# The second layer's nine tap products in pairs over neighbouring PSUM banks, with the last sum on VectorE and the statistics on ScalarE

**Profiler page.** One profiled execution on the slowest core, in us unless ns is written; L12 is line 12 of the kernel. 1 busy time (PEld: TensorE's weight loads), 2 busy tenths in 40 slices (PEclk: granted clock), 3 DMA queues, 4 the chain that ended last, 5 costly groups with the idle time before them and its releaser, 6 DMA issues.

```text
span 2382.6 us, 23949 instructions; the slowest of 8 cores (2377.3 to 2382.6 us)
## 1 busy us (share of the span) xinstructions
PE 1800.5 (76%) x6990; PEld 820.7 (34%) x6990; DVE 2219.6 (93%) x2218; ACT 1416.8 (59%) x2337; POOL 2028.6 (85%) x658
## 2 busy tenths in 40 slices
PE   4577777677777767777776777777479999799888
PEld 1122222222222222222222222222135555598776
DVE  4799999999999999999999999999979999799866
ACT  1666776777677777666777776676532222365433
POOL 1599999999999999999999999999959899665465
PEclk9788888888888888888888888888799999899999
DMA  5777776677777666777766677776610000000001
GB/s 166 122 116 108 116 120 100 102 114 120 107 112 125 99 102 114 118 108 115 121 101 101 110 122 108 111 126 101 105 42 1 0 0 1 1 13 13 12 27 45
DMA packets 121570, 205.31 MB, mean 86 GB/s; under 512 B 21728, under 2 KB 27104, under 8 KB 120544
## 3 DMA queue, kind: packets, MB, share of 16 engines
q1 hardware_dynamic: 120960, 203.18, 51.8%
q10 hardware_dynamic: 480, 0.60, 0.2%
HBM read 12.86 MB, written 4.19 MB: 7 GB/s over the span
## 4 chain that ended last, share of the span: by engine, by line
POOL 25%; issue 16%; PE 15%; DVE 15%; ACT 13%; SPq 9%; DMA 6%; ACTq 0%; POOLq 0%; DVEq 0%
PE bank L445 15%; POOL arena L1121 14%; SPq L372 9%; DVE arena L1309 5%; POOL over L1140 5%; DMA arena<-arena 5%; ACT bank L803 3%; DVE arena L1321 3%; POOL over L1143 3%; DVE v_part L1451 2%; ACT L882 1%; POOL over L1146 1%; ACT bank L885 1%; ACT arena L897 1%; ACT L808 1%
## 5 line engine op out<-in xcount | busy, mean ns | idle before, releaser
L1309 DVE TENSOR_TENSOR_SCAN arena<-bank,state,arena 128x512 f32<-128x512 f32 x1024 | 1224.9, 1259 | 3.3 <-ACT bank L803 2.0
L1121 POOL TENSOR_TENSOR arena<-arena 128x2048 f32<-128x2048 f32 x254 | 1145.0, 4538 | 3.1 <-DMA arena<-arena 3.1
L803 ACT ACTIVATE bank<-arena,small 128x512 f32<-128x512 f32 x1024 | 699.5, 688 | 417.6 <-DVE arena L1309 413.5
L445 PE MATMUL bank<-arena,w_early 128*128 128x512 f32 x960 | 544.3, 691 | 60.6 <-ACT arena L860 37.1
L1131 POOL TENSOR_TENSOR arena<-arena 128x2048 f32<-128x2048 f32 x96 | 433.9, 4519 | 85.8 <-ACT state L789 85.8
L445 PE MATMUL bank<-arena,w_c 128*128 128x512 f32 x704 | 394.2, 695 | 120.8 <-DVE arena L1329 120.3
L445 PE MATMUL bank<-arena,small 128*32 128x512 f32 x2048 | 294.2, 670 | 216.6 <-DVE arena L1321 207.5
L1321 DVE TENSOR_TENSOR arena<-arena,bank 128x2048 f32<-128x2048 f32 x159 | 359.8, 2263 | 14.3 <-PE bank L445 14.2
L445 PEld LDWEIGHTS bank<-arena,w_early 128*128 128x128 f32 x960 | 196.8, 220 | 415.9 <-issue 371.1
L445 PEld LDWEIGHTS bank<-arena,w_c 128*128 128x128 f32 x704 | 154.1, 224 | 316.2 <-issue 163.2
L445 PE MATMUL bank<-v_part,w_hl 128*128 128x256 f32 x1728 | 226.4, 291 | 13.9 <-DVE v_part L1451 13.7
(11 more groups left out here) (148 smaller groups left out, 1903.3 us busy)
## 6 DMA issues: line engine op xcount, KB each, us to landing
arena<-arena SPq DMA_DIRECT2D x512, 256.0 KB, 4.7
arena<-arena SPq DMA_DIRECT2D x764, 64.0 KB, 4.0
xres<-in_x SPq DMA_DIRECT2D x7, 1024.0 KB, 16.7
out<-arena SPq DMA_DIRECT2D x16, 256.0 KB, 2.0
arena<-over SPq DMA_DIRECT2D x32, 64.0 KB
arena<-in_w SPq DMA_DIRECT2D x2, 576.0 KB, 5.5
xres<-in_x SPq DMA_DIRECT2D x2, 512.0 KB, 25.0
arena<-in_conv_rows SPq DMA_DIRECT2D x1, 512.0 KB, 25.6
```

The lines of the kernel that those rows point to most:

```text
L445: return pe.matmul(dst, lhs, rhs, start=start, stop=stop)
L803: act.activation(da_ps[i % DA_BANKS][:, :], delta_rep[h][:, d, :], ACT.Exp, scale=a_neg[:, QUADS * k + d:QUADS * k + d + 1]).then_inc(S["d ...
L1121: pool.tensor_tensor(chain[q % X_BUFS], du_rep[h], b_sb[g].unsqueeze(1).broadcast_to([C, QUADS, T]), ALU.mult).then_inc(S["drive_ready"], 1)
L1309: dve.tensor_tensor_scan(x, da_ps[i % DA_BANKS][:, :], x, state[:, QUADS * k + d:QUADS * k + d + 1], ALU.mult, ALU.add).then_inc(S["scan_r ...
```

**Starting point.**

| | before |
|---|---|
| median of 3 runs | 2384.11 us (2383.74 to 2451.59) |
| the profiled execution's own time | 2384.42 us |
| its span, slowest of 8 cores | 2382.6 us |
| layer 1's tap products, first and last start | 1767.7 and 2043.6 us |
| busy in 1900 to 1950 us, of 50: PE, VectorE, ScalarE, GpSimd | 49.03, 48.15, 13.90, 49.06 us |
| granted clock there | 1.00 |
| L1422 product, mean of one | 680 ns |
| L1395 update, L1389 rest, L1383 low columns, L1198 statistics | 740, 757, 679, 681 ns |

**Computes.**

```python
# layer 0 (Mamba block) has run; x is [4, 128, 128, 128]
x = x + _L1_conv_ref(_gn(x), w_kg, b_kg, w_pw, b_pw)      # the layer of this change
x = x + _L2_conv_ref(_gn(x), ...)                          # 3x3 convolution with a gate
x = x + _L3_conv_ref(_gn(x), ...)                          # 3x3 convolution and 16 x 16 Fourier modes

def _L1_conv_ref(x, w_kg, b_kg, w_pw, b_pw):
    G, K = 4, 3
    kernel = conv(x, w_kg, 3x3, pad 1, groups=G) + b_kg    # 36 maps: 9 taps for each of 4 groups
    kernel = kernel.reshape(b, G, K * K, h, w)
    patches = stack([xp[:, :, i:i + h, j:j + w] for i in range(K) for j in range(K)])
    out = (patches * kernel[:, :, None]).sum(axis=3)       # 9 products per channel and pixel, summed
    return conv(out, w_pw, 1x1, groups=G) + b_pw

def _gn(v, G=32, eps=1e-5):                                # mean and variance over 4 channels x all pixels
    return (v - m) / sqrt(s + eps)
```

**Change tried.** VectorE multiplies two taps with one instruction: the eight banks become one PSUM tensor, the source is a view whose outer step is the distance of two taps in the window, and the four banks become two slots of two (SLOTS). A tile has five product instructions, four of two taps and one of the ninth. TensorE spreads two taps per signal. GpSimd's last sum of 512 elements is gone: its third sum writes both halves into pair_sum, VectorE adds one half to the ninth tap (add_last, two tiles later), and pointwise multiplies that sum and the other half. pointwise moves from one tile to two tiles later, to one place between the spreads; the two steps of the kernel maps are put at other places too. The statistics of layer 1 are no longer taken by VectorE's bn_stats: the update yields the tile's sum, and ScalarE squares the tile with a running sum (keep_squares1, three tiles later); the norm after the layer goes by moments(), as the one before it does.

```diff
 RING = 2
-BC_BANKS = 4
+SLOTS = 2
+TAP_PAIRS = (0, 2, 4, 6, 8)
+TAP_OPS = len(TAP_PAIRS)
 SMALL = 128 + DS
...
 TURN_LAG, DFT_LAG, TURNED_LAG, KEEP_LAG = 1, 2, 3, 4
-BY_COLUMNS_AT, LOW_AT, JOIN_AT, REST_AT = (4, 5, 6), 0, (1, 3), 6
 PADW = W + 2
...
             w_parts.append([outer[:, 0], outer[:, 2], mid[:, 0:3, :], mid[:, 3:6, :]])
+        pair_sum = [v.rearrange("p (k t) -> p k t", k=2) for v in (dft_flat[:, 2048:2048 + 2 * T], out_both)]
         dft_wt = dft_flat.rearrange("p (f c) -> p f c", f=2 * MODES)
...
         mid2 = take(ROWS * PAIRS).rearrange("p (r j) -> p r j", r=ROWS)
+        col_kept, kern_kept = take(T), take(T)
         o_t = take(T).rearrange("p (j k) -> p j k", j=4)
...
-        bank = [ctx.enter_context(nc.psum_tensor(f"bank{k}", [C, T], F32)) for k in range(8)]
+        psum = ctx.enter_context(nc.psum_tensor("psum", [C, 8 * T], F32))
+        bank = [psum[:, T * k:T * (k + 1)] for k in range(8)]
         work0, work1 = bank[0], bank[1]
...
                 pe.wait_ge(S["mv_ready"], s)
-                if layer == 1:
+                if layer in (1, 2):
                     mm(work0[:, 0:2], groupmat, totals).then_inc(S["gmean_ps"], 1)
...
                 pe.wait_ge(S["x1_upd"], t + 1)
-                mm(bank[p][:, :], w_pw[:, :], prods[p][:, TAPS - 1, :], stop=False)
-                pe.wait_ge(S["sump_ready"], t + 1)
-                mm(bank[p][:, :], w_pw[:, :], prods[p][:, 0, :], start=False).then_inc(S["pw_ready"], 1)
+                pe.wait_ge(S["tail_sum"], t + 1)
+                mm(bank[p], w_pw[:, :], prods[p][:, TAPS - 1, :], stop=False)
+                mm(bank[p], w_pw[:, :], pair_sum[p][:, 1, :], start=False).then_inc(S["pw_ready"], 1)
+            def pointwise_taps(t, p, j):
+                for k in range(TAP_PAIRS[j], min(TAP_PAIRS[j] + 2, TAPS)):
+                    pointwise_tap(t, p, k)
...
                     pe.wait_ge(S["x1_upd"], t + 1)
-                pe.wait_ge(S["prod1_ready"], TAPS * t + k + 1 + BC_BANKS)
+                pe.wait_ge(S["prod1_ready"], TAP_OPS * t + k // 2 + 1 + SLOTS)
                 m = mm(bank[p][:, :], w_pw[:, :], prods[p][:, k, :], start=(k == 0), stop=(k == TAPS - 1))
...
+            def spread_taps(t, p, j):
+                k, g = TAP_PAIRS[j], TAP_OPS * t + j
+                pe.wait_ge(S["prod1_ready"], g + 1)
+                for i in range(k, min(k + 2, TAPS)):
+                    m = mm(bank[4 + 2 * (g % SLOTS) + i - k], tap_sel[:, i, :], hl[p][:, :])
+                m.then_inc(S["bc_ready"], 1)
             def tile1(t, p, seen, left):
-                for k in range(TAPS):
-                    if k == 0:
-                        pe.wait_ge(S["kl_ready"], t + 1)
-                    pe.wait_ge(S["prod1_ready"], TAPS * t + k + 1)
-                    mm(bank[4 + (TAPS * t + k) % BC_BANKS][:, :], tap_sel[:, k, :], hl[p][:, :]).then_inc(S["bc_ready"], 1)
-                    if not left and k >= BC_BANKS:
-                        pointwise_tap(t, p, k - BC_BANKS)
-                    if left and k in JOIN_AT:
-                        join_columns(t + 1, JOIN_AT.index(k))
-                    if left == 2 and k in BY_COLUMNS_AT:
-                        by_columns(t + 2, BY_COLUMNS_AT.index(k))
-                if seen:
-                    pointwise(t - 1, 1 - p)
+                pe.wait_ge(S["kl_ready"], t + 1)
+                spread_taps(t, p, 0)
+                if left:
+                    join_columns(t + 1, 0)
+                spread_taps(t, p, 1)
+                if left:
+                    join_columns(t + 1, 1)
+                    spread_taps(t, p, 2)
+                if seen == 2:
+                    pointwise(t - 2, p)
+                if not left:
+                    spread_taps(t, p, 2)
+                spread_taps(t, p, 3)
+                if left == 2:
+                    by_columns(t + 2, 0)
+                if not left:
+                    pointwise_taps(t, p, 0)
+                spread_taps(t, p, 4)
+                if left == 2:
+                    by_columns(t + 2, 1)
+                    by_columns(t + 2, 2)
             tiles(tile1)
-            for k in range(TAPS - BC_BANKS, TAPS):
-                pointwise_tap(TILES - 1, 1, k)
+            for j in (1, 2, 3):
+                pointwise_taps(TILES - 1, 1, j)
+            pointwise(TILES - 2, 0)
+            pointwise_taps(TILES - 1, 1, 4)
...
                 s = layer + 1
-                if layer == 1:
+                if layer in (1, 2):
                     act.wait_ge(S["gvar_ready"], s)
...
                 else:
-                    act.wait_ge(S["gvar_ps"], s if layer == 0 else s - 1)
+                    act.wait_ge(S["gvar_ps"], s if layer == 0 else s - 2)
                     act.activation(glog, gvar_ps, ACT.Ln, bias=eps_gn).then_inc(S["glog_ready"], 1)
...
+            squares = [dft_flat[:, lo:lo + T] for lo in (3072, 3584)]
+            def keep_squares1(t):
+                act.wait_ge(S["x1_upd"], t + 1 + RING)
+                if t == 0:
+                    act.wait_ge(S["neg_ready"], 4)
+                    act.wait_ge(S["mv_ready"], 2)
+                if t >= 2:
+                    act.wait_ge(S["stats_done"], 2 * TILES + t - 1)
+                act.activation(squares[t % 2], px(t), ACT.Square, bias=neg_mean,
+                               accum_out=tile_sums[:, 1, t:t + 1]).then_inc(S["stats_done"], 1)
...
                     high_kernels(t + 1, 1 - p)
+                if t >= 3:
+                    keep_squares1(t - 3)
                 if left == 2:
...
             tiles(tile1)
+            keep_squares1(TILES - 3)
...
             act.wait_ge(S["w_mixed"], 3)
-            act.wait_ge(S["bc_ready"], TAPS * TILES)
+            act.wait_ge(S["bc_ready"], TAP_OPS * TILES)
             round_weights(w_parts[0])
+            for t in range(TILES - 2, TILES):
+                keep_squares1(t)
             group_norm(2)
...
                 for half in range(2):
-                    pool.wait_ge(S["prod1_ready"], TAPS * t + 4 * (half + 1) + BC_BANKS)
+                    pool.wait_ge(S["prod1_ready"], TAP_OPS * t + 2 * (half + 1) + SLOTS)
                     lo = 4 * half
...
                                        ALU.add).then_inc(S["addp_done"], 1)
-                pool.wait_ge(S["addp_done"], 3 * t + 2)
-                pool.tensor_tensor(pr[:, 0:2, :], pr[:, 0:2, :], pr[:, 4:6, :],
-                                   ALU.add).then_inc(S["addp_done"], 1)
-                pool.wait_ge(S["addp_done"], 3 * t + 3)
-                pool.tensor_tensor(pr[:, 0, :], pr[:, 0, :], pr[:, 1, :], ALU.add).then_inc(S["sump_ready"], 1)
+                pool.wait_ge(S["addp_done"], 2 * t + 2)
+                if t >= 2:
+                    pool.wait_ge(S["pw_ready"], t - 1)
+                pool.tensor_tensor(pair_sum[p], pr[:, 0:2, :], pr[:, 4:6, :], ALU.add).then_inc(S["sump_ready"], 1)
             tiles(tile1, TILES - 1)
...
-            def moments():
+            def moments(s):
                 dve.tensor_reduce(totals, tile_sums[:, :, :], mybir.AxisListType.X, ALU.add).then_inc(S["mv_ready"], 1)
-                dve.wait_ge(S["gmean_ps"], 2)
-                dve.wait_ge(S["neg_ready"], 2)
+                dve.wait_ge(S["gmean_ps"], s)
+                dve.wait_ge(S["neg_ready"], 2 * s - 2)
                 dve.tensor_scalar(dmean, work0[:, 0:1], (H * W) ** -0.5, shift_scaled, ALU.mult,
                                   ALU.add).then_inc(S["gmean_ready"], 1)
-                dve.wait_ge(S["gmean_ready"], 3)
+                dve.wait_ge(S["gmean_ready"], 2 * s - 1)
                 dve.scalar_tensor_tensor(out=gvar, in0=dmean, scalar=dmean, in1=work0[:, 1:2], op0=ALU.mult,
...
                 dve.tensor_scalar(gmean, work0[:, 0:1], 1.0 / (H * W), None, ALU.mult).then_inc(S["gmean_ready"], 1)
-                scale_shift(2)
+                scale_shift(s)
...
                 dve.memset(spare, 0.0)
-                if layer == 1:
-                    return moments()
+                if layer in (1, 2):
+                    return moments(s)
                 dve.bn_aggr(mv, stats[:, :, :].rearrange("p t s -> p (t s)")).then_inc(S["mv_ready"], 1)
...
+            def shift_by_mean():
+                dve.tensor_scalar(neg_mean, gmean, -1.0, None, ALU.mult).then_inc(S["neg_ready"], 1)
+                dve.tensor_scalar(shift_scaled, gmean, -float((H * W) ** 0.5), None, ALU.mult).then_inc(S["neg_ready"], 1)
             group_norm(0)
-            dve.tensor_scalar(neg_mean, gmean, -1.0, None, ALU.mult).then_inc(S["neg_ready"], 1)
-            dve.tensor_scalar(shift_scaled, gmean, -float((H * W) ** 0.5), None, ALU.mult).then_inc(S["neg_ready"], 1)
+            shift_by_mean()
...
+            def by_taps(t, p, j):
+                k, g = TAP_PAIRS[j], TAP_OPS * t + j
+                if t >= 2 and k == 8:
+                    dve.wait_ge(S["pw_ready"], t - 1)
+                if t >= 2 and k == 0:
```

(71 more changed lines are left out.)

**Forecast.** GpSimd set the pace at 8.4 us a tile; afterwards VectorE's 7.7 plus waits of 0.85, 0.5 and 0.2 make about 9.25 us, 0.75 more. Over some 30 tiles 22 us, less a few at the norm: plus 16, 2400 us (2368 to 2420).

**After the run.** The edit cost 1.3% of the run time.

| | before | after |
|---|---|---|
| lowest run | 2383.74 us | 2414.14 us |
| span of one and the same core (core 0) | 2379.5 us | 2407.4 us |
| one tile of layer 1 in the steady loop | 8.50 us | 9.34 us |
| VectorE's product instructions of layer 1 | 288 of 680 ns | 128 of 1218 ns and 32 of 686 ns |
| GpSimd busy in 1900 to 1950 us (core 0) | 49.06 us | 38.36 us |

The ratio of the times is 1.0126, with a 95% interval from 1.0097 to 1.0156: slower by 1.3%.

The account below looks back on a forecast made before the run.

Parts of the forecast that it names:

- The two costs that were named: Layer 1's tile loop: VectorE's last sum waits about 0.85 us for GpSimd; TensorE's larger lumps cost about 0.5 and 0.2 us.
- GpSimd falls from 8.4 to 7.1 us a tile and stops setting the pace: Layer 1's tile loop: GpSimd drops its 1.28 us sum and keeps three sums, 7.1 us instead of 8.4.
- A product of two taps takes a spacing of 1.14 us instead of twice 0.6: VectorE's products in layer 1: each pair saves 0.06 us, four pairs some 0.25 us per tile.
- VectorE's own work is 7.7 us a tile: Layer 1's tile loop: pairs save some 0.25 us, statistics 0.6, the new sum adds 0.6, leaving about 7.7 us.
- The last sum waits about 0.85 us for GpSimd: VectorE's new last sum, both operands in SBUF, waits about 0.85 us per tile while GpSimd's second and third sums run.
- TensorE's lumps cost 0.5 and 0.2 us: Fourth product waits about 0.5 us for the pointwise block, the next tile's first about 0.2 us behind two by-column products.
- The argument for a faster kernel: Layer 1's loop: last sum falls into GpSimd's gaps, blocks overlap; tile 7.7 to 8.0 us, kernel about 2366 us.
- A few microseconds come back at the norm: Norm after layer 1: a matmul and an aggregation leave the chain, taking a few us off 22, to plus 16 us.

**Why the prediction was right, and where its terms were off.**

The prediction was 2400 us (2368 to 2420), slower by less than 2%. The time was 2414 us, slower by 1.26%: the direction held, and the time lies in the range, 14 us above its point. The two costs that were named are the two that the runs show. That the tile came so close (9.25 us forecast, 9.34 measured) is partly luck: against the measured terms the forecast had VectorE's work 0.32 and the wait for GpSimd 0.13 us too small, and TensorE's two waits 0.16 and 0.2 us too large.

**The main cause.** A tile of layer 1 takes 9.34 us instead of 8.50, 31 times. Counted along VectorE it is 8.02 us of its own work, 0.98 us of waiting for GpSimd and 0.34 us of waiting for TensorE. Two things bring the waits. The new sum on VectorE reads both operands from SBUF while GpSimd is summing, and takes 1.66 us instead of 0.68 us; with one operand taken from PSUM (which leaves the ninth product out of the result) it takes 0.68 us, the tile 8.88 us, and the kernel 2398 us, 0.7% less than the changed one's 2414 us (lowest runs, from two measurements). And TensorE's two pointwise products stand in one block between the third and fourth spreads, and start only when that sum has ended; with the sum on GpSimd again, so that VectorE doesn't have it at all, the tile still takes 8.88 us, and 8.54 us once that block stands behind the first spread.

**GpSimd falls from 8.4 to 7.1 us a tile and stops setting the pace.** It did: two sums of 2.37 and one of 2.44 us are 7.2 us, and it was busy for 38.36 of 50 us, against 49.06 before. It gained nothing, as the others were as full: relief of the slowest engine is worth no more than the distance to the next one.

**A product of two taps takes a spacing of 1.14 us instead of twice 0.6.** Two in a row take 2.34 us, so the spacing is about 1.12 to 1.17. The pairing saves next to nothing per element, as forecast: an instruction of 1024 elements measures 1218 ns, two of 512 measured 680 ns each with overlap. The Trainium skill, page VectorE: DVE Perf Modes, section on the TRN2 errata, gives (N + 151) / 0.96 ns for a float32 tensor_tensor addition, which makes an estimate of 1224 ns at N = 1024 and 691 ns at 512; this trace's multiplications, with one operand in PSUM, agree within 2% (1218 and 680 to 686 ns).

**VectorE's own work is 7.7 us a tile.** This step missed. With the wait for GpSimd and one pointwise product both taken away (the sum's operand from PSUM, the ninth tap left out) the tile took 8.03 us with VectorE busy for 49.6 of 50 us; 9.34 less 0.98 of waiting for GpSimd and 0.34 for TensorE gives 8.02 as well. The profile before would have given 7.9: VectorE was busy for 48.15 of 50 us, 8.19 us of a tile of 8.50, less 0.25 for the pairs, less 0.6 for the statistics, plus 0.6 for the new sum. By spacings in the trace after, the five products take 1.26 + 2.34 + 1.15 + 0.60 = 5.35 us where the forecast's four of 1.14 and one of 0.6 make 5.16. The other four take 2.67 us where 2.54 were left of the 7.7: the low part of the maps 0.79 (1990.91 to 1991.70), the update with its read of the accumulator 0.68 (1991.70 to 1992.38), the low columns 0.59 (1994.13 to 1994.72), the new sum without its wait 0.61.

**The last sum waits about 0.85 us for GpSimd.** Right in kind and close in size: 0.98 us. What the two-operand addition of the weight mix had shown in one place before (2.58 us for 384 elements) is the same here in each tile. Three readings tie it to GpSimd: whenever it begins inside a GpSimd sum (29 of 31 times on core 0) it ends 0.54 to 0.56 us after that sum does, it takes 0.68 us with an operand from PSUM, and it takes 0.68 us with both operands in SBUF the two times that GpSimd is idle. The Trainium skill states this rule on the page SBUF — State Buffer, section Who interferes with whom: a VectorE instruction with two SBUF inputs contends with a GpSimd instruction that reads SBUF, one with a single SBUF input doesn't. The traces agree on both halves (1.66 and 0.68 us).

**TensorE's lumps cost 0.5 and 0.2 us:** the fourth product waits for the block of two pointwise products, the next tile's first product for two products of the kernel maps. The first wait was 0.34 us, the second did not show: the next tile's first product follows without a gap. The forecast added these to VectorE's sum, and that the two causes cover each other it didn't say. The runs show it: without the wait for GpSimd the tile falls by 0.46 us, with one pointwise product less by 0.36, with both by 1.31. Without VectorE's wait the tile stops at 8.88 us, with VectorE idle before its products until TensorE is done: this second limit lay close behind the 9.34 us. The argument for a faster kernel, that the sum falls into GpSimd's gaps and the blocks overlap (7.7 to 8.0 us a tile, 2366 us), came near only with both costs taken out, in a kernel that leaves work out: 8.03 us and 2371.89 us.

**A few microseconds come back at the norm.** This step missed too: the forecast took 6 us off, for a matmul and an aggregation that leave the norm. The norm was 1.5 us shorter, and the last tile cost more than that: VectorE waited 3.58 us for TensorE in front of one product, and about 1.7 us more passed between the last product and the last update. The forecast had no term for either. That wait began with TensorE at a granted clock of 0.50, after idle times of up to 2.61 us, and the same row of two matmuls took 2.05 us instead of 1.10; by estimate about 2 us of the 3.58 are this. The sum by measured terms is 26 us for 31 tiles, 3.8 in the last tile, 1.7 behind it, less 1.5 at the norm and 0.9 at the start: 29.1 us at layer 2's first output, where the forecast had 16.

Not settled: which part of the remaining wait for TensorE belongs to the later place of the column products and which to the block. Only the block was moved.

**What to carry to other kernels.**

Before an operation is moved from GpSimd to VectorE, look where its operands lie: with both in SBUF and GpSimd busy, a 0.68 us addition took 1.66 us, with one in PSUM or with GpSimd idle it did not. When several engines are nearly full, write down each one's pace (here, after the change, GpSimd 7.2, the loop through TensorE 8.9, VectorE 8.0 us a tile and 9.0 with its wait). The largest is a lower bound only: where one engine's wait delays what the other waits for, as the last sum delays the pointwise block, the tile takes longer than each (9.34 us). A term removed is worth only the way down to the next, so two fixes that give 0.46 and 0.36 us alone can give 1.31 together. A block of matmuls costs by its place: moving the same two products to a point where TensorE would have waited anyway took 0.34 us off a tile.

**What the runs showed of the hardware.**

- A wait of VectorE for GpSimd is in no idle column: L1463 has 0.0 us of idle time before it, and the wait is in its duration. It shows only as a spread of one form's durations. On core 0 after, minimum, median and maximum in ns:

```profile
L1463 DVE TENSOR_TENSOR over<-over,arena x31: 681/1658/2212, 1782.7 to 2071.3; 128x512 f32<-128x512 f32 x31
```

  and the same line with an operand from PSUM:

```profile
L1463 DVE TENSOR_TENSOR over<-psum,arena x31: 679/681/682, 1782.3 to 2056.3; 128x512 f32<-128x512 f32 x31
```

- GpSimd hardly pays for it: its third sum, beside which VectorE waits, takes 2.44 us, and it takes 2.44 to 2.45 us with the operand from PSUM and without the sum as well (medians of 31).
- A VectorE product may run over two neighbouring PSUM banks: 1218 ns for 1024 elements, with hardly any extra time at the border. Another operation of this kernel multiplies 2048 elements by a PSUM operand that stays in one bank, and takes 2263 ns ((2263 - 1218) / 1024 is 1.02 ns per element, (1218 - 680) / 512 is 1.05).
- Taking a tile's sum along with the update costs VectorE a second instruction of 83 ns, and 11 ns on the first (751 against 740); the statistics instruction that it replaces took 681.
- TensorE's granted clock fell to 0.50 in the last tile (2061 to 2064 us on core 0), after idle times of 1.85, 0.66 and 2.61 us; the same row of two matmuls took 2.05 us there and 1.10 us at 1.00.
